# Transformer block and graph attention in one kernel: casts of hT ahead of GpSimd's low parts, nT2 rounded by ScalarE, kv projections beside the first attention values

## The diff under test

- nT2: ScalarE writes the rounded half of each feature tile from PSUM first, then the float32 ones; VectorE only subtracts. TensorE's first MLP product starts as soon as the first feature tile is rounded, and runs both output tiles 0 and 2 for it before the second. VectorE's subtraction stands behind one more graph output.
- hT: GpSimd waits for all four casts before its first low part. VectorE normalises the next batch's rows behind the second cast rather than the first.
- graph attention: the value rows are projected right behind the key rows, into a free part of the same PSUM bank, before the first attention values; VectorE's expansion of them (`graph_values`) comes first in its second half. ScalarE's copy of the key rows waits for both.
- TensorE's order: the second half of the next queries goes ahead of the transposes of `sf`, the transposes of `v` go behind one more head, and head 7 goes ahead of the key projections.

```diff
--- before.py
+++ after.py
@@ -200,11 +200,6 @@
         bk = [ctx.enter_context(nc.psum_tensor(f"bk{i}", [P, 512], F32)) for i in range(8)]
         QK_BK = bk[4], bk[0]
         S_BK, ST_BK, MAX_BK = bk[0:2], bk[2:4], (bk[7], bk[6], bk[6])
-
-        def values_bank(a):
-
-            return bk[1] if a is None else bk[7]
-
 
         w_cond, w_cond2, w_qkv, w_ow1 = sem("w_cond"), sem("w_cond2"), sem("w_qkv"), sem("w_ow1")
         w_w2, w_gat, w_gsq = sem("w_w2"), sem("w_gat"), sem("w_gsq")
@@ -427,7 +422,7 @@
                     for j in range(NM // 2):
                         if j == HT_LOW_DVE:
                             continue
-                        pool.wait_ge(hT_hi, NM // 2 * b + j + 1)
+                        pool.wait_ge(hT_hi, NM // 2 * (b + 1))
                         nc.gpsimd.tensor_tensor(hT[1][:, 2 * j:2 * j + 2], hT_f32[:, 2 * j:2 * j + 2],
                                                 hT[0][:, 2 * j:2 * j + 2], ALU.subtract).then_inc(hT_low, 1)
                 if h is not None and a is not None:
@@ -582,7 +577,7 @@
                                              bias=col[:, C_BSELF + k:C_BSELF + k + 1]).then_inc(sfT_hi, 1)
 
                 def graph_key_rows():
-                    act.wait_ge(kh_psum, b + 1)
+                    act.wait_ge(vp_psum, b + 1)
                     act.wait_ge(khT_psum, b)
                     nc.scalar.activation(khr[:], bk[5][:, 0:P], ACT.Copy).then_inc(khr_done, 1)
 
@@ -620,7 +615,7 @@
                         features_in()
                     if a is not None and n == 5:
                         high_maxima(2)
-                    if b is not None and n == 5:
+                    if b is not None and n == 6:
                         graph_key_rows()
                     if h is not None and n == 7:
                         high_parts(0, qp, q_stack, NSLOT, C_BQ)
@@ -659,10 +654,11 @@
                     act.wait_ge(h_psum, NM // 2 * a)
                     if b is None:
                         act.wait_ge(ada_done, 8)
-                    for k in range(ND):
-                        nc.scalar.activation(nT2_f32[:, k], bk[2][:, k * L:(k + 1) * L], ACT.Identity,
-                                             bias=ada[:, 1, 2 + k, bass.ds(a, 1)],
-                                             scale=ada[:, 1, k, bass.ds(a, 1)]).then_inc(nT2_done, 1)
+                    for dst, done in ((nT2[0], nT2_hi), (nT2_f32, nT2_done)):
+                        for k in range(ND):
+                            nc.scalar.activation(dst[:, k], bk[2][:, k * L:(k + 1) * L], ACT.Identity,
+                                                 bias=ada[:, 1, 2 + k, bass.ds(a, 1)],
+                                                 scale=ada[:, 1, k, bass.ds(a, 1)]).then_inc(done, 1)
 
             every_batch(act, step)
 
@@ -791,7 +787,7 @@
                     for j in range(NM // 2):
                         dve.wait_ge(gelu_done, NM * b + 2 * j + 2)
                         nc.vector.tensor_copy(hT[0][:, 2 * j:2 * j + 2], hT_f32[:, 2 * j:2 * j + 2]).then_inc(hT_hi, 1)
-                        if j == 0:
+                        if j == 1:
                             rows_normalised()
                         if j == HT_LOW_DVE:
                             dve.wait_ge(hT_hi, NM // 2 * b + j + 1)
@@ -871,11 +867,11 @@
 
                 def graph_values():
 
-                    dve.wait_ge(vp_psum, b + 1)
+                    dve.wait_ge(khr_done, b + 1)
                     dve.wait_ge(o2_psum, U * b)
                     nc.vector.tensor_tensor(
                         VB[:, :, :, 0:CV].rearrange("p d c (j g) -> p (d c) j g", j=CH),
-                        values_bank(a)[:, 0:P].rearrange("p (e o g) -> p e o g", o=1, g=HD)
+                        bk[5][:, 2 * P:3 * P].rearrange("p (e o g) -> p e o g", o=1, g=HD)
                         .to_broadcast([P, ND2 * NC, CH, HD]),
                         mask4.rearrange("p (o j q) -> p o j q", o=1, q=1).to_broadcast([P, ND2 * NC, CH, HD]),
                         ALU.mult).then_inc(vb_done, 1)
@@ -905,6 +901,8 @@
                         rden2[:, u].rearrange("p (c j o) -> p c j o", j=CH, o=1).to_broadcast([P, NC, CH, HD]),
                         ALU.mult).then_inc(o2_done, 1)
 
+                if b is not None:
+                    graph_values()
                 heads_out(0)
                 if a is not None and b is None:
                     weight_parts(5, gsq_f32, gsq)
@@ -918,7 +916,6 @@
                     edge_sums()
                 heads_out(1)
                 if b is not None:
-                    graph_values()
                     if a is not None:
                         edge_bias()
                     graph_scores(0)
@@ -961,11 +958,8 @@
                                             row[:, R_BV:R_BV + 1].rearrange("p o (h d) -> p o h d", d=HD)
                                             .to_broadcast([P, NT, NH, HD]), ALU.add).then_inc(v_done, 1)
 
-                def parts_for_mlp():
-                    for k in range(ND):
-                        dve.wait_ge(nT2_done, ND * a + k + 1)
-                        nc.vector.tensor_copy(nT2[0][:, k], nT2_f32[:, k]).then_inc(nT2_hi, 1)
-                    dve.wait_ge(nT2_hi, ND * (a + 1))
+                def low_part_for_mlp():
+                    dve.wait_ge(nT2_done, ND * (a + 1))
                     nc.vector.tensor_tensor(nT2[1], nT2_f32, nT2[0], ALU.subtract).then_inc(nT2_lo, 1)
 
                 if h is not None and a is None:
@@ -973,10 +967,10 @@
                 if b is not None:
                     graph_out(0)
                     graph_out(1)
-                if a is not None:
-                    parts_for_mlp()
-                if b is not None:
                     graph_out(2)
+                if a is not None:
+                    low_part_for_mlp()
+                if b is not None:
                     graph_out(3)
 
             every_batch(dve, step)
@@ -1085,19 +1079,28 @@
 
 
 
+                def hidden(m):
+                    return bk[G_BK[m // 2]][:, m % 2 * L:(m % 2 + 1) * L]
+
+                if b is not None:
+                    pe.wait_ge(w_split, 4)
+                    pe.wait_ge(quest_done, 1)
+                    for k in range(ND):
+                        pe.wait_ge(nT2_hi, ND * b + k + 1)
+                        for m in (0, 2):
+                            if k == 0 and not (isinstance(b, int) and b == 0):
+                                pe.wait_ge(o2_done, U * (b - 1) + m // 2 + 1)
+                            for n in (0, 1):
+                                mm(hidden(m), w1[PASSES[n][0]][:, k, m * P:(m + 1) * P], nT2[0][:, k, 0:L],
+                                   start=(n == 0 and k == 0), stop=False)
                 everything = range(3)
-                for m, passes in ((0, (0, 1)), (2, (0, 1)), (0, (2,)), (1, everything), (2, (2,)),
-                                  *((m, everything) for m in range(3, NM))):
+                for m, passes in ((0, (2,)), (1, everything), (2, (2,)), *((m, everything) for m in range(3, NM))):
                     if b is not None:
-                        if m == 0 and 0 in passes:
-                            pe.wait_ge(nT2_hi, ND * (b + 1))
-                            pe.wait_ge(w_split, 4)
-                            pe.wait_ge(quest_done, 1)
                         if m % 2 == 0 and 0 in passes and not (isinstance(b, int) and b == 0):
                             pe.wait_ge(o2_done, U * (b - 1) + m // 2 + 1)
                         if m == 0 and 2 in passes:
                             pe.wait_ge(nT2_lo, b + 1)
-                        last = project(bk[G_BK[m // 2]][:, m % 2 * L:(m % 2 + 1) * L], w1, nT2, m * P, passes)
+                        last = project(hidden(m), w1, nT2, m * P, passes)
                         if m % 2:
                             last.then_inc(h_psum, 1)
 
@@ -1185,11 +1188,9 @@
 
                 def graph_value_rows():
 
-                    if a is not None:
-                        pe.wait_ge(qh_done, ND2 * ND * b + ND)
                     for k in range(ND):
                         for j in range(CH):
-                            last = mm(values_bank(a)[j * KROW:(j + 1) * KROW, 0:P], kvT[:, k],
+                            last = mm(bk[5][j * KROW:(j + 1) * KROW, 2 * P:3 * P], kvT[:, k],
                                       gout[:, k, j * P:(j + 1) * P], start=(k == 0), stop=(k == ND - 1))
                     last.then_inc(vp_psum, 1)
 
@@ -1202,8 +1203,6 @@
                         pe.wait_ge(qh_done, ND2 * ND * b + ND)
                         if h is not None:
                             pe.wait_ge(rest_done, 2 * ND * h + ND)
-                    if u == 1:
-                        pe.wait_ge(vb_done, b + 1)
                     if u == NT:
                         pe.wait_ge(qh_done, ND2 * ND * (b + 1))
                     w = HPT * NONGT
@@ -1229,6 +1228,7 @@
 
                 scores(10)
                 shifted(0)
```

(16 more changed lines are left out.)

## What the kernel has to compute

```python
normed = adaln(x, cond, w_adaln1, b_adaln1)
q, k, v = (normed @ w.T + b for each)            # 16 heads of 16
attn = softmax(q k^T / sqrt(16)) v
x = x + attn @ wo.T + bo
normed = adaln(x, cond, w_adaln2, b_adaln2)
h = gelu(normed @ w1.T + b1)                     # 1024 wide
v = x + h @ w2.T + b2

sf = concat(v, q_exp) @ W_self.T + b_self        # q_exp: cond, or 0 for an all-zero row
kv = sf[:, :20]
for d in 0, 1:                                   # adjacency, and its transpose
    w = softmax(where(mask, qh kh^T / sqrt(16), NEG) + bias)
    sf_out += (w kv) Wout[d] + bout[d]
out = v + relu(sf_out)
```

## Where the time went without the edit

| | |
|---|---|
| time, median of 3 runs | 451.78 us (450.59 to 452.99) |
| the profiled execution | 452.2 us, span 450.4 us |
| TensorE matmul, busy | 416.5 us (92%) |
| TensorE weight load, busy | 371.5 us (82%) |
| VectorE, busy | 349.9 us (78%) |
| ScalarE, busy | 243.1 us (54%) |
| GpSimd, busy | 167.5 us (37%) |

### One profiled run, no edit

The page is one execution under the profiler, slowest core; times in us unless marked ns, Lnnn a source line. Parts: engine busy times, 40 slices in busy tenths (PEclk is TensorE's granted clock), DMA queues, the critical chain, the costliest instruction groups (busy, mean ns, idle before and its releaser), DMA issues.

```text
span 450.4 us, 10447 instructions
## 1 busy us (share of the span) xinstructions
PE 416.5 (92%) x3684; PEld 371.5 (82%) x3684; DVE 349.9 (78%) x775; ACT 243.1 (54%) x475; POOL 167.5 (37%) x180
## 2 busy tenths in 40 slices
PE   3969999999999999999999999999999999989995
PEld 3856799879896898779897998789887998679884
DVE  1577568968988789868988789868997799868564
ACT  6336536564736564656636564656646472647223
POOL 7710116042633245043623255043704252334524
PEclk9959999999999999999999999999999999999999
DMA  7980620045001520053001610052001600110000
GB/s 259 328 242 3 170 74 1 1 120 126 25 3 49 129 67 24 1 149 91 23 1 48 166 50 1 16 154 71 23 1 53 164 23 4 26 54 23 1 2 23
DMA packets 19705, 31.46 MB, mean 70 GB/s; under 512 B 2256, under 2 KB 12000, under 8 KB 19424
## 3 DMA queue, kind: packets, MB, share of 16 engines
q1 hardware_dynamic: 19680, 31.13, 24.0%
HBM read 16.16 MB, written 2.11 MB: 41 GB/s over the span
## 4 chain that ended last, share of the span: by engine, by line
issue 37%; PE 27%; POOL 17%; DVE 11%; DMA 4%; ACT 2%; POOLq 1%; SPq 1%; DVEq 0%
PE bk L1003 6%; POOL hT_lo_part L431 4%; POOL s L471 3%; PE bk L1028 3%; PE bk L1118 3%; PE bk L1080 3%; PE bk L1012 2%; PE bk L1152 2%; PE bk L1053 2%; DMA KS<-mask_scratch 2%; DVE mx L742 2%; POOL acc L460 1%; POOL x L440 1%; PE bk L994 1%; POOL x L464 1%
## 5 line engine op out<-in xcount | busy, mean ns | idle before, releaser
L742 DVE TENSOR_REDUCE mx<-bk 128x2 f32<-128x512 f32 x128 | 84.1, 684 | 8.2 <-PE bk L1053 7.8
L1053 PE MATMUL bk<-KS,QS 126*128 126x256 f32 x256 | 54.0, 299 | 5.0 <-DVE mx L742 4.1
L1080 PE MATMUL bk<-QS,KS 128*128 128x256 f32 x256 | 53.7, 302 | 0.3
L451 POOL TENSOR_TENSOR adj_i<-adj_i,edge 128x880 f32<-128x880 f32 x8 | 15.3, 1919 | 100.8 <-DVE cnt L768 100.8
L611 ACT ACTIVATE cw_f<-bk 128x512 f32<-128x512 f32 x64 | 36.3, 595 | 26.4 <-PE bk L1080 25.5
L1053 PEld LDWEIGHTS bk<-KS,QS 126*128 126x128 f32 x256 | 39.4, 194 | 9.8 <-DVE mx L742 8.1
L471 POOL TENSOR_TENSOR s<-s,mx 128x320 f32<-128x320 f32 x32 | 23.3, 729 | 60.7 <-DVE mx L893 60.7
L1080 PEld LDWEIGHTS bk<-QS,KS 128*128 128x128 f32 x256 | 37.7, 188 | 9.8 <-issue 5.7
L611 ACT ACTIVATE PT_late<-bk 128x512 f32<-128x512 f32 x64 | 36.3, 596 | 7.1 <-PE bk L1080 6.1
L431 POOL TENSOR_TENSOR hT_lo_part<-hT_lo_part_f,cw 128x512 fp32r<-128x512 f32 x24 | 32.0, 1334 | 17.4 <-DVE cw L793 17.2
L514 ACT ACTIVATE hT_lo_part_f<-bk,col 128x256 f32<-128x256 f32 x64 | 26.8, 472 | 16.4 <-PE bk L1003 15.8
(11 more groups left out here) (153 smaller groups left out, 1122.0 us busy)
## 6 DMA issues: line engine op xcount, KB each, us to landing
QS<-qp SPq DMA_DIRECT2D x24, 256.0 KB, 4.3
KS<-kp SPq DMA_DIRECT2D x24, 256.0 KB, 3.6
adj_i<-in_adj SPq DMA_DIRECT2D x8, 440.0 KB, 3.3
xt<-in_x SPq DMA_DIRECT2D x8, 256.0 KB, 3.2
x<-in_x SPq DMA_DIRECT2D x8, 256.0 KB, 2.7
out<-acc SPq DMA_DIRECT2D x8, 256.0 KB, 2.2
ow_lo_f<-in_ow_w SPq DMA_DIRECT2D x1, 1280.0 KB, 10.7
gw<-in_gat_w SPq DMA_DIRECT2D x1, 1280.0 KB, 14.2
```

The lines of the kernel that those rows point to most:

```text
L742: nc.vector.tensor_reduce(mx[:, t, n:n + 2], S_BK[j % 2][:].rearrange("p (h q) -> p h q", h=2), AX_X, ALU.max).then_inc(max_done, 1)
L1053: last = mm(S_BK[j % 2][:, i * L:(i + 1) * L], QS[0:SCORE_K, n + i, t * P:(t + 1) * P], KS[0:SCORE_K, n + i, :], start=True, stop=True)
L1080: last = mm(ST_BK[n % 2][:, t * L:(t + 1) * L], KS[:, n, t * P:(t + 1) * P], QS[:, n, :], start=True, stop=True)
```

## Measured

New time over old: 1.0086, so slower.

The changed kernel took 456.20 us (median of 7; 454.94 to 457.38) against 451.78 us for the kernel before (now of 7 runs): ratio 1.0086, 95% interval 1.0061 to 1.0110, so 4.4 us slower.

What follows compares the result with a forecast made beforehand. The prediction took TensorE to bound the kernel, busy 48.23 us of a steady 50.0 us period. Six periods at 0.45 us gave 2.7 us, less 1 us for the last two MLPs: about 1.7 us less, 450.1 us, range 446 to 454.

Steps and rivals of the forecast that it cites:

- 0.45 us a period: Steady periods: about 0.3 us stays from holding GpSimd and reordering casts, perhaps 0.15 us from moving the transposes of v.
- 1.7 us were forecast: Steady MLP: with the normalisation behind the second cast, the last cast, ended at 222.80, should end near 221.1.
- the waits moved as forecast: Steady MLP: nT2's first wait goes, about 0.3 us returns; two other waits go (0.8 us), mostly returning as GpSimd wait.
- most of the 0.45 us was to come from the hold: Steady MLP: of 0.8 us of waits removed, most comes back as a wait for GpSimd and 0.3 us a period stays.
- six such periods, 2.7 us: Whole kernel: the gain of 0.45 us was counted in six periods, 2.7 us.
- took 1 us back for them: Last two MLPs: fewer or no scores beside them to cover GpSimd, so 1 us of the gain was taken back.
- What was held neutral: TensorE's order: moving the kv projections and the second query half only changes where their waits stand, no gain or loss.
- The way to a slower kernel that the prediction named: Last cast no earlier than 222.80, GpSimd ends at 226.8, seven periods lose 1.4 us each: 461 us; slower by over 0.5%: 0.16.

## Afterwards

### Why the prediction was wrong

The prediction was 450.1 us, in a range of 446 to 454, with a small gain; the kernel took 456.20 us, 4.4 us more than before.

**The main cause.** The change makes GpSimd wait for all four casts of hT before it makes its three low parts of 1.27 us each; I call this wait the hold. With that one wait put back to one cast each, and all the rest of the change kept, the kernel took 452.00 us, 0.9994 of the kernel before (0.9967 to 1.0022); put into the kernel before as its only edit, the hold made it 2.1 us slower (1.0048, 1.0023 to 1.0073). It is paid at the end: with the hold taken out of the last two MLPs alone, the time was 452.32 us.

**The steady period: right in size, but not for the reason given.** The forecast was 0.45 us a period, and four periods, from batch 1 to batch 5, took 198.29 us instead of 199.86, 0.39 us each. The last cast ended 1.66 us earlier, counted from the start of the addition of the previous batch's MLP output (40.86 us behind it instead of 42.52; 1.7 us were forecast), and the waits moved as forecast: 0.43 us for the rounded nT2 became 0.40 us for its low part; VectorE's subtraction fell from 1.66 to 0.69 us; 0.82 us of waits for a cast and a maximum went and 0.71 us of waits for GpSimd came. The attribution was off, though: most of the 0.45 us was to come from the hold. With the hold taken out again the period was no longer (198.02 us for four): VectorE's subtraction took 0.69 us there too, TensorE waited 0.79 us for a cast, and the slow instructions were now two row normalisations, 2.67 us together instead of 0.73. In the kernel before, the hold alone won 0.25 us a period ((199.86 - 198.87) / 4). What the hold wins is thus won by the rest of the change as well, and not twice; that the forecast met the size was in part luck. The sum also counted six such periods, 2.7 us. Four won 1.57 us, the one from batch 0 to 1 won 0.07, and the stretch up to batch 0's MLP output lost 0.73: 0.9 us.

**The step that failed: the MLPs without enough scores beside them.** The prediction saw that the last two have fewer or no scores to cover GpSimd and took 1 us back for them, a number without a sum behind it. Counted from one batch's MLP output to the next, they cost 0.93 and 3.40 us, 4.3 us together, in the traced execution. With the hold taken out and the rest of the change kept it was 0.32 and 0.14 us, so the hold makes 3.9 of them. In the MLP of batch 6 TensorE's weight loads waited 1.2 us for GpSimd's low parts, which before they had not waited for at all. The last MLP's 3.40 us are made up like this:

- TensorE stood 2.44 us for GpSimd's low parts, which ended 3.8 us after the last cast (from 420.48 to 424.27), and 0.19 us for a cast, where before it had stood 0.96 us for a cast: 1.7 us. The hold alone, in the kernel before, with the same waits and no fall of the clock, lost 1.59 us in the same stretch.
- TensorE's clock, which had no term in the prediction, then fell to half. The sixteen products from 424.67 to 428.00 took 3.33 us against 1.88 us before (421.05 to 422.93): 1.45 us. With idle products put into these waits of the changed kernel, the clock stayed at 1.00 and the stretch was 1.44 us shorter.
- The rest is 0.3 us. With the hold taken out the stretch was still 0.14 us longer than before; TensorE's weight loads wait 0.5 us for nT2's low part at this MLP's start, with the hold and without it. What makes the remainder is not shown.

The first of these could have been summed from the profile before. In a steady period of the kernel before, TensorE reaches the last of GpSimd's low parts about 2.7 us after the end of the last cast (from 222.80 to about 225.48), because scores stand in between; without scores it has ten products there, 1.2 us at the 0.118 us of one (estimated from six in 0.71 us, 421.05 to 421.76), and GpSimd needs 3.8. That makes 2.6 us of idle TensorE, where 0.96 stood before. I put one number on the end of the kernel instead of counting that MLP's instructions.

**What was held neutral was about neutral.** TensorE's waits for `v` and `sf` fell from 1.0 and 2.2 us over the execution to 0.3 and 0.2; waits for score maxima at their transposes (2.5 us against 0.3) and for the exponentials (1.4) came in their place. With the hold out, the whole rest of the change is worth nothing that could be measured (0.9994): the 1.84 us that its traced execution won in four periods are partly paid for at the start (0.41 us to batch 0's MLP output) and the end (0.32 and 0.14 us). The way to a slower kernel that the prediction named, a last cast that comes no earlier, was not the one taken: the last cast came 1.66 us earlier. (That way's own sum, 451.78 us and seven times 1.4, is 461.6 and not 461.)

**What stays open** is how the 4.4 us between the medians divide. The hold alone cost 2.1 us and the rest of the change nothing that could be measured, which leaves 2.3 us; with intervals of about 0.25% to either side of each ratio that may be noise or something that the two do only together. The clock's fall in the last MLP, 1.45 us in the one execution that was traced, is a candidate. How often it falls there is not known. Mean clocks below 0.981 were granted in three of the changed kernel's seven executions, in one of ten with the hold alone, and in none of ten with the idle products or of 31 of the kernel before. But the mean covers the start as well: in the traced execution of the changed kernel the clock was also still at 0.50 from 33 to 34 us, where the kernel before had 1.00, and its first 45.75 us took 1.72 us longer.

### What to carry to other kernels

When one engine's work is held so that another runs undisturbed, count what then stands behind the release, at the held engine's own pace: three subtractions of 1.27 us cost 0.71 us of waits in a period with other products to run, which the waits that went paid for, and 2.4 us of idle TensorE in the one round that had none. A pipelined loop's first and last rounds need a sum of their own, for the work that hides a delay in the middle is missing there. And a wait on TensorE can cost twice, as one execution here showed: once as idle time and once in the clock that follows.

### What the runs showed of the hardware

Where VectorE and GpSimd worked at once here, VectorE lost the more. Before, VectorE's subtraction started at 220.81, inside a GpSimd subtraction that ran from 220.52 to 221.92, and took 1.66 us, which is 0.97 more than alone; it ended 0.55 us after GpSimd's. Of the two row normalisations of that batch, the one that started with a GpSimd subtraction (218.34 and 218.35) took 1.45 us and the other 0.40, against 0.41 each after the change. GpSimd gained almost nothing when it ran undisturbed: a mean of 1.28 us in this period after 1.32 before. The maxima over PSUM, four in 2.66 us beside GpSimd's 3.76 us, kept their 0.68 us. The Trainium skill's page "SBUF — State Buffer", section "Who interferes with whom", says that a VectorE instruction with two inputs in SBUF contends with a GpSimd instruction that reads SBUF, that the port pair the two share is an exclusive lock, held by whoever issues first, and that a VectorE reduction never contends on trn2. This case's trace agrees: the subtraction that started second took 1.66 us against 0.69 alone, and the reductions took 0.68 us throughout.

The clock's fall was new to me: TensorE stood for 0.82, 0.93 and 0.69 us with a few products in between, and the clock was halved for about 3.4 us; with waits of the same sum in another kernel it was not. The Trainium skill's page "TensorE: Matmul & The Clock Gate", section "What's actually happening", says that the gate follows how busy TensorE has been lately and that the point at which the clock rises varies between runs. The first agrees with this case: with idle products in the waits the clock stayed at 1.00. The second would fit the later rise at the start of one execution. That the fall comes in some executions of one kernel and not in others no run here shows: the fall (48.54 us from batch 6 to 7) and its absence (46.73 us) were seen in one execution each of two kernels.
